# Another order of work for the first attention block, on all engines

## The edit

Only the order of the lists before the first step changes, and which engine does three jobs: the input products of blocks 2 and 3 (`mod_x`) and the copy of block 0's keys (`kT`) go from GpSimd to VectorE. ScalarE scales the hidden weights behind the queries of block 0, casts them later, and does its four exponentials in one run. VectorE copies both its query tiles ahead of `modulated(1)` and does the head norms of block 1 between the tiles of block 0. GpSimd subtracts `wh_lo` last. TensorE computes the values of block 0 ahead of `modulate(1)`, has 30 filler products instead of 24, and moves the bias, `modulate`, `project_qkv(2, ...)` and `values_1`.

```diff
 # GpSimd
-            gp.wait_ge(ld_x[2], 16)
-            G.tensor_tensor(mod_x[:, 2, :, :], xT_sb[:, 2, :, :], ...).then_inc(modx_pool, 1)
-            gp.wait_ge(wh_cast, 1)
-            G.tensor_tensor(wh_lo[:, :], wh_sb[:, :], wh_hi[:, :], ALU.subtract).then_inc(wh_split, 1)
             for T in range(TILES):
                 max_parts_0(T)
             turn_cos_1(0) ... turn_sin_1(1)
-            G.tensor_tensor(mod_x[:, 3, :, :], xT_sb[:, 3, :, :], ...).then_inc(modx_pool, 1)
+            for h in range(2):
+                turn_add_1(h)
             row_norms(0)
             for h in range(2):
-                turn_add_1(h)
-            for h in range(2):
                 scale_heads_1(h)
-            for g in range(KV):
-                G.tensor_copy(kT[head_rows(g), :, 0:ROWS], kT_0[head_rows(g), :, g, :]).then_inc(keys_kept, 1)
+            gp.wait_ge(wh_cast, 1)
+            G.tensor_tensor(wh_lo[:, :], wh_sb[:, :], wh_hi[:, :], ALU.subtract).then_inc(wh_split, 1)
 # ScalarE
             values_0_spread()
-            (gate_scale register; wh_sb scaled in two parts; wh_hi cast)
             for h in range(2):
                 upper(0, h, 0)
                 upper(0, h, 1)
             ...
             queries_out(0, 3, 2)
+            (gate_scale register; wh_sb scaled in two parts; bias_T copied)
             qkv_out(1, 0)
             lowered_out(0, 0)
             qkv_out(1, 1)
             lowered_out(0, 1)
-            exps_0(0)
-            exps_0(1)
             square(1)
+            for T in range(TILES):
+                exps_0(T)
             yT_out(0, 1)
-            exps_0(2)
-            exps_0(3)
+            (wh_hi cast)
             yT_out(0, 3)
             A.activation(h0_f[:, :], cond_sb[:, :], ACT.Copy, scale=H_SCALE).then_inc(h0_ready, 1)
-            (bias_T copied; wx_sb scaled between y_square(0, 0..3); values_out(0))
+            (wx_sb scaled; then y_square(0, 0..3))
             qkv_out(2, 0)
             qkv_out(2, 1)
+            values_out(0)
             ...
-            square(2)
             ynT_out(0)
             (upper(1, ...) four times)
+            square(2)
 # TensorE
+            values_0()
             modulate(1)
-            idle(24, 7)
-            values_0()
+            idle(30, 7)
             ...
             score_rows_0(0)
             score_rows_0(1)
+            score_rows_0(2)
             project_qkv(1, 0)
-            score_rows_0(2)
             score_rows_0(3)
+            (bias turned)
+            lowered_queries(0, 0)
             project_qkv(1, 1)
-            lowered_queries(0, 0)
             lowered_queries(0, 1) ... lowered_queries(0, 3)   # score_cols_0(0), (1) between
+            score_cols_0(2)
+            score_cols_0(3)
             weigh_0(0)
-            score_cols_0(2)
             weigh_0(1)
-            score_cols_0(3)
-            turn_tile(0, 0)
+            modulate(2)
             weigh_0(2)
-            turn_tile(0, 1)
             weigh_0(3)
-            (bias turned)
+            turn_tile(0, 0), turn_tile(0, 1)
+            project_qkv(2, 0)
             turn_tile(0, 2)
             turn_tile(0, 3)
-            values_1()
-            modulate(2)
+            project_qkv(2, 1)
             (fill_bias(0); four products of h0_f with wh_sb)
-            project_qkv(2, 0)
-            project_qkv(2, 1)
+            values_1()
             (projection weights turned)
-            idle(3, 0, keep=True)
             turn_block(0)
+            modulate(3)
             idle(2, 0, keep=True)
             project_0(0)
             project_0(1)
             ...                                                # fill_piece(0, 0, g)
-            modulate(3)
 # VectorE
             lower(0, 0)
             lower(0, 1)
+            scale_x(2)
             queries_out(0, 0)
+            queries_out(0, 2)
             modulated(1)
-            maxima_0(0)
-            queries_out(0, 2)
-            for T in range(1, TILES):
+            (ternary(PROJ_C, 0..1))
+            for T in range(TILES):
                 maxima_0(T)
+            (ternary(PROJ_C, 2..4))
             lowered_out(0, 2)
             lowered_out(0, 3)
-            (ternary(PROJ_C, 0..9) between yT_out(0, 0), yT_out(0, 2) and normalise(0, 0..3); modulated(2))
+            scale_x(3)
             sum_squares(1, 0)
             sum_squares(1, 1)
-            for n in range(2):
-                head_norm(1, n)
+            (head_norm(1, 0..1); yT_out(0, 0); modulated(2); head_norm(1, 2); yT_out(0, 2);
+             normalise(0, T) and head_norm(1, 3 + T) in turn; head_norm(1, 7..9); ternary(PROJ_C, 5..9))
+            for g in range(KV):
+                V.tensor_copy(kT[head_rows(g), :, 0:ROWS], kT_0[head_rows(g), :, g, :]).then_inc(keys_kept, 1)
             (yn_tok of tiles 1 and 3; ynT copied)
-            (head_norm(1, 2..9) around them)
             residual_0(0)
-            residual_0(1)
-            sum_squares(2, 0)
-            sum_squares(2, 1)
             modulated(3)
             lower(1, 0)
             lower(1, 1)
+            residual_0(1)
+            sum_squares(2, 0)
+            sum_squares(2, 1)
```

More of the change, by code:

```diff
@@ L230, in adaln_attention_lstm_ffn @@
         modx_ready = sem("modx_ready")
-        modx_pool = sem("modx_pool")
         lin_ready = sem("lin_ready")
@@ L647, in _ @@
             G.memset(h_max[:, :], 0.0).then_inc(ffn_pads, 1)
-            gp.wait_ge(ld_x[2], 16)
-            G.tensor_tensor(mod_x[:, 2, :, :], xT_sb[:, 2, :, :], ysT[:, :].unsqueeze(2).broadcast_to([P, B, ROWS]),
-                            ALU.mult).then_inc(modx_pool, 1)
             gp.wait_ge(ld_bias, 16)
@@ L666, in _ @@
             turn_sin_1(1)
-            gp.wait_ge(ld_x[3], 16)
-            G.tensor_tensor(mod_x[:, 3, :, :], xT_sb[:, 3, :, :], ysT[:, :].unsqueeze(2).broadcast_to([P, B, ROWS]),
-                            ALU.mult).then_inc(modx_pool, 1)
+            for h in range(2):
+                turn_add_1(h)
             row_norms(0)
             for h in range(2):
-                turn_add_1(h)
-            for h in range(2):
                 scale_heads_1(h)
-            gp.wait_ge(keysT_ready, 2)
-            gp.wait_ge(rotated, 4)
-            for g in range(KV):
-                G.tensor_copy(kT[head_rows(g), :, 0:ROWS], kT_0[head_rows(g), :, g, :]).then_inc(keys_kept, 1)
-                gp.wait_ge(keys_kept, g + 1)
+            gp.wait_ge(wh_cast, 1)
+            G.tensor_tensor(wh_lo[:, :], wh_sb[:, :], wh_hi[:, :], ALU.subtract).then_inc(wh_split, 1)
             max_parts(1, 0)
@@ L893, in _ @@
             values_0_spread()
[L894 to L901, removed]
             for h in range(2):
@@ L908, in _ @@
             queries_out(0, 3, 2)
+            scale = ac.alloc_register("gate_scale")
+            ac.wait_ge(factor_ready, 1)
+            ac.reg_load(scale, wexp[0:1, 2:3])
+            ac.wait_ge(ld_wh, 16)
+            for part, i in GATE_SCALES:
+                A.activation(wh_sb[:, part], wh_sb[:, part], ACT.Copy, scale=gate_f[:, i:i + 1]).then_inc(wh_scaled, 1)
+            ac.wait_ge(bias_turned, 1)
+            A.activation(bias_T[:, :], bank[4][0:PARTS * GATES, 0:P // 2].bitcast(BF16), ACT.Copy).then_inc(biasT_ready, 1)
             qkv_out(1, 0)
@@ L912, in _ @@
             lowered_out(0, 1)
-            exps_0(0)
-            exps_0(1)
             square(1)
+            for T in range(TILES):
+                exps_0(T)
             yT_out(0, 1)
-            exps_0(2)
-            exps_0(3)
+            ac.wait_ge(wh_scaled, 2)
+            A.activation(wh_hi[:, :], wh_sb[:, :], ACT.Copy).then_inc(wh_cast, 1)
             yT_out(0, 3)
             A.activation(h0_f[:, :], cond_sb[:, :], ACT.Copy, scale=H_SCALE).then_inc(h0_ready, 1)
-            ac.wait_ge(bias_turned, 1)
-            A.activation(bias_T[:, :], bank[4][0:PARTS * GATES, 0:P // 2].bitcast(BF16), ACT.Copy).then_inc(biasT_ready, 1)
-            y_square(0, 0)
             ac.wait_ge(ld_wx, 16)
@@ L926, in _ @@
                 A.activation(wx_sb[:, part], wx_sb[:, part], ACT.Copy, scale=gate_f[:, 2 + i:3 + i]).then_inc(wx_scaled, 1)
-                y_square(0, 1 + i)
-            y_square(0, 3)
-            values_out(0)
+            for T in range(TILES):
+                y_square(0, T)
             qkv_out(2, 0)
             qkv_out(2, 1)
+            values_out(0)
             ac.wait_ge(proj_turned, 1)
@@ L1078, in modulate @@
             def modulate(k):
[L1079 to L1082, removed]
+                pe.wait_ge(modx_ready, k + 1)
                 if k in (1, 2):
@@ L1412, in _ @@
             score_rows_0(1)
+            score_rows_0(2)
             project_qkv(1, 0)
-            score_rows_0(2)
             score_rows_0(3)
+            pe.wait_ge(bias_ready, 1)
+            claim(4)
+            E.transpose(bank[4][:, 0:P // 2].bitcast(BF16)[0:PARTS * GATES, :], bias_part[:, :, :].rearrange("p c g -> p (c g)"),
```

(60 more changed lines are left out.)

## What the kernel has to compute

```python
def _L0_cond_ref(Efou, y, weight):
    ys = y * scale
    d = jax.lax.rsqrt(jnp.einsum('bi,io->bo', ys * ys, weight * weight) + EPS)
    return jnp.einsum('bsi,io->bso', Efou * ys[:, None, :], weight) * d[:, None, :]
...
x = x + attn(cond(x, cond_1024, cond_weight), w_qkv, w_proj, q_gain)   # 16 heads of 8, 4 key heads, causal,
                                                                       # rms norms, rotary, ternary weights
x = x + ffn(lstm(x, cond_1024, Wx, Wh, b), clip_x, clip_down, w_gate, w_up, w_down)   # 128 LSTM steps
```

## The kernel as it stood

| | us |
|---|---|
| median of 3 runs | 317.39 (316.71 to 317.44) |
| the profiled execution | 317.04 |
| its span in the trace | 315.2 |
| TensorE matmuls busy | 268.5 (85%) |
| VectorE busy | 228.9 (73%) |
| ScalarE busy | 170.3 (54%) |
| GpSimd busy | 51.2 (16%) |

### Profiler output for the unedited kernel

The page is one execution under the profiler, slowest core; times in us unless marked ns, Lnnn a source line. Parts: engine busy times, 40 slices in busy tenths (PEclk is TensorE's granted clock), DMA queues, the critical chain, the costliest instruction groups (busy, mean ns, idle before and its releaser), DMA issues.

```text
span 315.2 us, 9644 instructions
## 1 busy us (share of the span) xinstructions
PE 268.5 (85%) x3692; PEld 162.0 (51%) x3692; DVE 228.9 (73%) x1093; ACT 170.3 (54%) x539; POOL 51.2 (16%) x103
## 2 busy tenths in 40 slices
PE   5977997699998989999898899898988877787973
PEld 2435873565666555665555566654444444433420
DVE  4865567788877877778688687666657766877895
ACT  6436545576665876767653665554323523224942
POOL 5762623201001000000010000001000000000653
PEclk9795999599999999999999999999999999999999
DMA  4700000000000000000000000000000000000004
GB/s 100 204 3 1 2 3 2 0 5 2 2 4 2 2 2 3 2 3 3 2 0 2 3 2 3 2 3 2 0 3 0 2 2 2 2 0 3 0 0 133
DMA packets 3917, 4.05 MB, mean 13 GB/s; under 512 B 1184, under 2 KB 2720, under 8 KB 3872
## 3 DMA queue, kind: packets, MB, share of 16 engines
q1 hardware_dynamic: 3504, 3.28, 3.9%
q10 hardware_dynamic: 368, 0.16, 0.2%
HBM read 2.40 MB, written 1.05 MB: 11 GB/s over the span
## 4 chain that ended last, share of the span: by engine, by line
PE 45%; DVE 31%; ACT 15%; issue 6%; DMA 1%; POOL 0%; ACTq 0%; DVEq 0%; POOLq 0%
PE bank L1477 15%; DVE h_hi L2065 5%; PE bank L1541 5%; DVE prod L2056 5%; DVE gates_sb L2059 5%; ACT gates_sb L1023 5%; ACT tanh_c L1028 4%; DVE neg_max L1820 4%; PE bank L1368 3%; ACT bank L1028 2%; PE bank L1218 2%; DVE h_lo L2070 2%; PE bank L1279 1%; DMA w_nat<-w_qkv 1%; PE bank L1239 1%
## 5 line engine op out<-in xcount | busy, mean ns | idle before, releaser
L1541 PE MATMUL bank<-ident_b,zero_w 128*128 128x512 bf16 x271 | 78.4, 383 | 0.0
L1023 ACT ACTIVATE gates_sb<-bank 128x64 f32<-128x64 f32 x128 | 28.7, 224 | 63.9 <-PE bank L1477 63.5
L1477 PEld LDWEIGHTS bank<-h_hi,wh_hi 128*128 128x128 f16 x508 | 22.8, 97 | 76.6 <-DVE h_hi L2065 67.5
L1477 PE MATMUL bank<-h_hi,wh_hi 128*128 128x16 f16 x508 | 32.7, 172 | 26.6 <-DVE h_hi L2065 25.3
L2056 DVE SCALAR_TENSOR_TENSOR prod<-gates_sb 128x32 f32<-128x32 f32 x128 | 24.6, 193 | 24.7 <-ACT gates_sb L1023 19.6
L1028 ACT ACTIVATE tanh_c<-gates_sb 128x16 f32<-128x16 f32 x88 | 19.0, 216 | 25.9 <-DVE gates_sb L2059 23.2
L1477 PE MATMUL bank<-h_lo,wh_hi 128*128 128x16 f16 x508 | 32.5, 172 | 0.2 <-DVE h_lo L2070 0.2
L1477 PE MATMUL bank<-h_hi,wh_lo 128*128 128x16 f16 x508 | 31.0, 169 | 0.0
L1541 PEld LDWEIGHTS bank<-ident_b,zero_w 128*128 128x128 bf16 x271 | 21.7, 98 | 17.4 <-issue 8.1
L2065 DVE TENSOR_TENSOR h_hi<-o_scaled,tanh_c 128x16 f16<-128x16 f32 x88 | 15.7, 178 | 17.4 <-ACT tanh_c L1028 17.2
L826 ACT ACTIVATE probs<-bank,gain_max 128x512 f32<-128x512 f32 (+1 forms) x40 | 27.0, 675 | 1.5 <-PE bank L1227 0.6
(11 more groups left out here) (272 smaller groups left out, 512.6 us busy)
## 6 DMA issues: line engine op xcount, KB each, us to landing
xT_sb<-xT SPq DMA_DIRECT2D x4, 256.0 KB, 5.1
outT<-probs SPq DMA_DIRECT2D x3, 256.0 KB, 2.5
wh_sb<-Wh SPq DMA_DIRECT2D x1, 256.0 KB, 2.7
wx_sb<-Wx SPq DMA_DIRECT2D x1, 256.0 KB, 5.1
outT<-probs SPq DMA_DIRECT2D x2, 128.0 KB, 3.1
ffn_nat<-w_down SPq DMA_DIRECT2D x1, 176.0 KB, 3.4
ffn_nat<-w_gate SPq DMA_DIRECT2D x1, 128.0 KB, 3.7
ffn_nat<-w_up SPq DMA_DIRECT2D x1, 128.0 KB, 3.4
```

Source lines behind the costliest of these rows:

```text
L1023: A.activation(gates_sb[:, now, 0:GATES * B], bank[(t // BANK_STEPS) % 2][:, slot:slot + GATES * B], ACT.Tanh, scale=scale).then_inc(gates ...
L1477: ins = E.matmul(bank[dst][:, col:col + B], w[:, g * P:(g + 1) * P], h[:, part, :], start=False, stop=True, skip_group_check=True)
L1541: E.matmul(bank[1 - ((t + 1) // BANK_STEPS) % 2][:, :], zero_w[:, :], ident_b[:, :].unsqueeze(1).broadcast_to([P, 4, P]), start=False, sto ...
```

## Forecast, written ahead of the run

Three waits were taken to bound the stage before the recurrence, VectorE's chain then setting its start near 48.8 us, 6.8 us earlier: 317.4 - 6.8 = 310.6 us, range 307.5 to 315.

## On the chip

The edit saved 1.3% of the run time.

The changed kernel takes 313.18 us in the median of four runs (311.55 to 314.00) against 317.07 for the kernel before (four runs as well, the three of the table and one more, 316.71 to 317.44): a ratio of 0.9871, 95% interval 0.9826 to 0.9915. The profiled execution took 311.55 us, the fastest of the four; its span is 309.8 us against 315.2.

What follows compares the result with a forecast made beforehand.

Steps and rivals of the forecast that it cites:

- three waits ahead of the recurrence: Between 20 and 56 us: ScalarE's late first stack copy, TensorE's idling before block 0's transposes, GpSimd's wait for block 1's norms.
- ScalarE's order and the gap on TensorE: Block 0's front: copies near 21.2, transposes at 23.0 instead of 25.81 (2.8 us), full clock, last row maximum near 28.5.
- About 5.5 us carry on to the last normalised tile: Block 0 after the last row maximum: with the exponentials in one run, about 5.5 us carry on to its last normalised tile.
- The wait for the late norms goes: Block 1's heads: with its norms inside VectorE's gaps, GpSimd's 4.67 us wait before scaling them at 52.80 goes.
- VectorE takes over three jobs, some 2.6 us in all: Before the recurrence: two products and kept keys on VectorE, 2.6 us; its chain sets the start near 48.8, 6.8 us earlier.
- a falling clock as its danger: TensorE still idles behind its filler, clock drops, start slips to about 57 us, 318.7 us; slower by over 0.3%: 0.06.
- What follows takes 259.6 us and stays: From the recurrence's start at 55.6 us to the end at 315.2: 259.6 us, unchanged.

## Looking back

### Why the prediction was right, and where its sum was wrong

The forecast was 310.6 us, 6.8 us faster, by three waits ahead of the recurrence that would go; measured were 313.18 us, 3.9 us faster.

**Main cause.** The kernel is faster because block 0's transposes start 3.2 us earlier (22.63 instead of 25.81 us) and run at full clock, and because the first two LSTM steps no longer meet a slow clock and a busy GpSimd. The front part alone (values first, weight scaling behind the queries, 30 filler products), put into the old kernel, brought the first LSTM product from 55.64 to 51.15 us and the time to 314.01 us, a ratio of 0.9914 against 0.9871 for the whole. The rest of the change gave 1.1 us of that back at the start (52.29) and won 1.9 us in the first two steps (3.58 us together instead of 5.49 with the front alone). Single moves of that rest, other than the kept keys, were not run by themselves.

**ScalarE's order and the gap on TensorE: right.** Expected were transposes near 23.0 us at full clock and the last row maximum near 28.5; the trace has 22.63, a clock of 1.00 from 25.8 to 32.3 us, and 27.9. With the old kernel's gap merely filled by 18 zero products, and nothing started earlier, the first LSTM product came 2.36 us earlier and the time was 315.57 us: the clock makes up about half of the front's 4.5 us. The first stack copy, forecast near 21.2, came at 19.73, because VectorE's rotation of the heads took 0.89 instead of 1.74 us without GpSimd's input product beside it (with the front part alone, which left that product on GpSimd, it took 1.74 and the copies came at 20.85). TensorE's filler set the start of the transposes, so this bought nothing there.

**"About 5.5 us carry on to the last normalised tile": too much.** This was a gain of 5.5 us, from a last row maximum that ends earlier, to be kept up to the last normalised tile of block 0; 4.1 us were left (39.77 instead of 43.91). The rest of the change lost the difference: with the front part alone in the old kernel the tile came at 38.57, 5.3 us earlier than before. The likely place is the new order on TensorE: with all four weighted sums ahead of the first turned tile, VectorE waits 1.45 us to copy its second output tile, because the buffer is only free once TensorE has turned the first. No run changes that order alone.

**"The wait for the late norms goes": right.** GpSimd scales the heads of block 1 at 41.90 instead of 52.80 us, ahead of the output tiles' transposes. What this is worth has no run to itself; from the residual to the first LSTM product the old kernel took 4.91 us (50.73 to 55.64) and the changed one 3.16 (49.13 to 52.29), so some 1.8 us, an estimate from these rows.

**"VectorE takes over three jobs, some 2.6 us in all": the step that failed.** They measured 0.68 and 0.98 us for the two products and 3.07 us for the kept keys, 4.7 us together, and the keys stood in the worst place: from 41.95 to 45.02 us, right ahead of two scaled output tiles whose norms had been ready at 41.94. The projection ternaries, forecast near 40.4, had come at 42.0, and the residual, forecast near 44.9, came at 49.13. (The forecast's own terms, 44.9 and 3.6 us of VectorE work, give a start of 48.5; it said 48.8.) With these four copies back on GpSimd and all else as changed, the first LSTM product came at 49.79 instead of 52.29 and the kernel took 309.92 us (ratio 0.9791), 1.0 us from the start that the forecast had (48.8). On GpSimd the four copies were hardly shorter, 2.61 us there and 3.08 in the old kernel: what they gained was a place in a list where nobody waited for them.

**The clock after the wait for these tiles: missing from the sum.** TensorE idled 3.12 us for the two tiles, and the granted clock was 0.71 on average from 45.4 to 50.8 us. With 14 zero products in that gap and the keys still on VectorE the clock was 1.00 and the first LSTM product came at 51.10: 1.2 of the keys' 2.5 us are the clock, or 1.5, as that trace lies 0.3 us later already at the tiles. The forecast had named a falling clock as its danger, but at the front of the stage, where it did not fall.

**"What follows takes 259.6 us and stays": wrong by 2 us, in the kernel's favour.** The changed kernel's profiled execution needs 309.8 - 52.3 = 257.5 us, and 1.84 of the 2.1 lie in the first two steps. Before, GpSimd copied the kept keys from 54.38 to 57.46 us, into the first step, where three operations on VectorE took 0.51, 0.62 and 0.39 us instead of 0.18, 0.17 and 0.17: 1.0 us longer together, as much as the first step was longer (2.76 instead of 1.75). This is the good side of having the keys done before the first step, on whichever engine: with them back on GpSimd ahead of the recurrence, the first step took 1.74 us (49.79 to 51.53). The second step's 0.8 us is the clock: the old kernel's TensorE came out of 4.39 us of idling at 0.50, the changed kernel's out of 2.50 us near full for another 2.2 us. This part is luck as far as the runs go: with 14 zero products ahead of the late transposes the clock was at 0.50 there, and the second step took 2.66 us again.

**Open.** The changed kernel's four executions spread over 2.5 us and the profiled one was the fastest, so its 5.5 us are more than the median's 3.9. Zero products in the gap ahead of the first step held the clock there but left a spread of 1.8 us (312.29 us); in that kernel's trace the clock averaged 0.64 from 111 to 120 us, in the middle of the recurrence, and three steps took 1.7 us longer than in the changed kernel's trace. Whether the changed kernel's slower executions have such a fall was not seen; the slowest of them (314.00 us) had the same mean granted clock as the fastest, 0.975, so the time spent at the lower level does not by itself explain the spread.

### What to carry to other kernels

When a job is moved to another engine, look at what stands behind it in that engine's list, not at its length alone: four copies that nobody needed yet held up two tiles that everybody needed. An idle TensorE can be paid for twice, once by the wait and once by the clock behind it (here about 1.3 and 1.2 us), and the price of the clock can be had separately by filling the gap with products of zeros. A gain in one stretch should be followed into the next engine's first instructions: some 1.0 us of the gain in the trace came from GpSimd copies that no longer ran beside the first step (three VectorE operations of 0.51, 0.62 and 0.39 us that now take 0.18, 0.17 and 0.17).

### What the runs showed of the hardware

VectorE's copies of the same shape took very different times, by what GpSimd did beside them. The line of the kept-key copies in the changed kernel (durations in ns, least, median, most), first all four, then the last:

```profile
L1939 DVE COPY h_ffn<-h_ffn x4: 290/782/1126, 41.9 to 44.7; 32x512 f16<-32x512 f16 x4
...
L1939 DVE COPY h_ffn<-h_ffn x1: 290/290/290, 44.7 to 44.7; 32x512 f16<-32x512 f16 x1
```

The three copies up to 44.7 us took 0.72 to 1.13 us each, beside two GpSimd products and a subtraction, and each ended about 0.15 us after the GpSimd instruction beside it (these ended at 42.65, 43.39 and 44.56); the fourth, with GpSimd idle, took 0.29. Four copies at 0.29 would be 1.2 us, an estimate from that row; so most of the 3.07 us is the collision. Other operations on SBUF show it too: two scaled tiles took 1.46 us beside GpSimd and 0.48 without. The Trainium skill ("SBUF — State Buffer", section "SBUF: two separate sides") says that VectorE in its faster modes and GpSimd share a pair of ports, and that the one that comes second is blocked until the other's instruction ends. The 0.29 against 0.72 to 1.13 us, and the ends of the three long copies, agree with it. What GpSimd would have taken without VectorE was not measured.

The granted clock fell at gaps of different length: after 4.06 us of idling it was 0.52 for the next 6.5 us, after 2.50 us it was 0.50 (with the filler ahead of the late transposes), while in the changed kernel, after 2.50 us too, it stood at 1.00 through the gap and near full until 55.5 us, and with the keys back on GpSimd a gap of 3.40 us passed at 1.00 and the next 2.6 us had 0.76. With the filler ahead of the first step it fell between 113 and 114 us, where TensorE had idled for no more than 0.5 us at a time since 108 us, and was 0.50 from 114 to 119; the changed kernel's trace has 1.00 there.
